# Attention with three score buffers instead of two, eight probability slots instead of four, and one wait for all of Q and K

### What is the reference?

```python
def _L0_attn_ref(x, W_qkv, W_o):          # x: (32, 2048, 1024), 16 heads of 64
    qkv = jnp.einsum('bsd,ed->bse', x, W_qkv)
    qkv = qkv.reshape(B, S, 3, H, dk).transpose(2, 0, 3, 1, 4)
    q, k, v = (qkv[0], qkv[1], qkv[2])
    ...
    q = _rope(q, positions)
    k = _rope(k, positions)
    scores = jnp.einsum('bhqd,bhkd->bhqk', q, k) / jnp.sqrt(jnp.float32(dk))
    causal = jnp.tril(jnp.ones((S, S), dtype=bool))
    scores = jnp.where(causal[None, None, :, :], scores, -jnp.inf)
    attn = jax.nn.softmax(scores, axis=-1)
    out = jnp.einsum('bhqk,bhkd->bhqd', attn, v)
    out = out.transpose(0, 2, 1, 3).reshape(B, S, H * dk)
    return jnp.einsum('bsd,ed->bse', out, W_o)
...
x = x + _L0_attn_ref(_layernorm(x, axis=-1), L0_attn_W_qkv, L0_attn_W_o)
x = x + _L0_ffn_ref(_layernorm(x, axis=-1), ...)
```

### Which lines change?

`pss` becomes one PSUM tensor of six banks, used as three buffers of 1024 columns; the two banks of `psq` are given back before `p2a`, so the stage still takes eight. `PT` has eight slots of 512 columns instead of four. The first scores of a sequence wait until all of Q and K are in `qkT`; before, the first scores of each head waited for that head's pair.

```diff
--- before.py
+++ after.py
@@ -235,10 +235,10 @@
                 qkT = self.sb(sc1, f"qkT{s}", [128, NH * S], BF16)
                 vsb = self.sb(sc1, f"v{s}", [128, NT * NH * 66], BF16)
                 self.p1(s, sc1, qkT, vsb)
+                scQ.close()
                 attnT = self.sb(scA, f"attnT{s}", [128, DC * S], BF16,
                                 side="right")
                 self.p2a(s, sc1, qkT, vsb, attnT)
-            scQ.close()
             with ExitStack() as sc2:
                 x1 = self.sb(sc2, f"x1_{s}", [128, NT * D], F32)
                 self.p2b(s, sc2, attnT, x1)
@@ -499,10 +499,11 @@
     def p2a(self, s, sc1, qkT, vsb, attnT):
         S, NQB = self.S, self.NQB
         with ExitStack() as sc:
-            PT = self.sb(sc, f"PT{s}", [128, 4 * 512], BF16)
+            PT = self.sb(sc, f"PT{s}", [128, 8 * 512], BF16)
             lrow = [self.sb(sc, f"lr{s}_{i}", [1, 512], F32) for i in range(2)]
             rb = [self.sb(sc, f"rb{s}_{i}", [64, 512], F32) for i in range(2)]
-            pss = [self.ps(sc, f"pss{s}_{i}", [128, 1024], F32) for i in range(2)]
+            pss6 = self.ps(sc, f"pss{s}", [128, 3072], F32)
+            pss = [pss6[:, i * 1024:(i + 1) * 1024] for i in range(3)]
             posb = [self.ps(sc, f"po{s}_{i}", [128, 512], F32) for i in range(2)]
             pso = posb
 
@@ -511,7 +512,7 @@
             def plan_pv(h, qb, i_hqb, K, exp_done, msk_done, js):
                 for j in js:
                     sigma = max(0, j - 4 * qb) * 128
-                    sl4 = j % 4
+                    sl4 = j % 8
                     wmask = msk_done.get(j, 0)
                     w_exp = exp_done[j // 2]
 
@@ -534,7 +535,7 @@
                          .then_inc(self.s_pvmm.h, 1)
                     self.add("tensor", _pv)
                     self.s_pvmm.inc()
-                    self.pt_free[j % 4] = self.s_pvmm.n
+                    self.pt_free[j % 8] = self.s_pvmm.n
 
             def plan_tail(h, qb, i_hqb):
                 w_pv = self.s_pvmm.n
@@ -577,13 +578,14 @@
                             j0, j1 = 2 * pl, 2 * pl + 1
                             gp = self.gpair
                             self.gpair += 1
-                            sl2 = gp % 2
+                            sl2 = gp % 3
                             w_free = self.pss_free[sl2]
                             qcol = (2 * (h // 2)) * S
                             kcol = (2 * (h // 2) + 1) * S
                             hb = 64 * (h % 2)
-                            w_head = (self.qkT_base + (2 * (h // 2) + 2) * NQB
-                                      if (qb == 0 and pl == 0) else 0)
+                            w_head = (self.qkT_base + NH * NQB
+                                      if (h == 0 and qb == 0 and pl == 0)
+                                      else 0)
 
                             def _smm(e, qb=qb, j0=j0, sl2=sl2, wf=w_free,
                                      qcol=qcol, kcol=kcol, hb=hb, wh=w_head):
@@ -612,7 +614,7 @@
 
                         newpend = []
                         for (pl, j0, j1, sl2, w_smm) in group:
-                            slot0 = j0 % 4
+                            slot0 = j0 % 8
                             w_pt = max(self.pt_free[slot0],
                                        self.pt_free[slot0 + 1])
 
@@ -633,7 +635,7 @@
                             for j in (j0, j1):
                                 if j >= 4 * qb:
                                     sigma = (j - 4 * qb) * 128
-                                    col = (j % 4) * 512 + sigma
+                                    col = (j % 8) * 512 + sigma
 
                                     def _msk(e, col=col, w=v_exp):
                                         e.wait_ge(self.s_exp.h, w)
```

### Where does the old version spend its time?

One profiled execution on the slowest core, in us unless ns is written; L12 is line 12 of the kernel. 1 busy time (PEld: TensorE's weight loads), 2 busy tenths in 40 slices (PEclk: granted clock), 3 DMA queues, 4 the chain that ended last, 5 costly groups with the idle time before them and its releaser, 6 DMA issues. The chain is left out here.

```text
span 6255.4 us, 47366 instructions; the slowest of 8 cores (6206.0 to 6255.4 us)
## 1 busy us (share of the span) xinstructions
PE 4258.7 (68%) x11412; PEld 1183.3 (19%) x11412; DVE 2246.9 (36%) x2561; ACT 1630.0 (26%) x1983; POOL 1415.0 (23%) x1736
## 2 busy tenths in 40 slices
PE   0166888885346788888336688888634678888843
PEld 0022111112112212112012211111201222121211
DVE  1244333334434333333434433333343443333344
ACT  0000444440000244442000044444000014444300
POOL 0027000002326400000341800000133450000033
PEclk9989555557569655556558955555656985555555
DMA  5410000001021000002021000000202100000101
GB/s 140 119 41 17 1 1 0 1 19 52 27 98 28 7 1 1 1 0 71 0 94 45 21 1 1 1 1 0 71 9 106 34 11 1 1 1 1 48 23 64
DMA packets 151776, 180.51 MB, mean 29 GB/s; under 512 B 89951, under 2 KB 110559, under 8 KB 151015
## 3 DMA queue, kind: packets, MB, share of 16 engines
q1 hardware_dynamic: 151532, 177.48, 9.1%
HBM read 133.41 MB, written 44.04 MB: 28 GB/s over the span
## 5 line engine op out<-in xcount | busy, mean ns | idle before, releaser
L623 ACT ACTIVATE PT<-pss,ecol_s 128x1024 bf16<-128x1024 f32 x1280 | 1355.6, 1110 | 1784.1 <-PE po L528 999.2
L560 DVE RECIPROCAL rb<-po 64x512 f32<-64x512 f32 x256 | 859.9, 3359 | 2144.8 <-PE po L550 2144.8
L595 PE MATMUL pss<-qkT 64*128 64x512 bf16 x2560 | 1247.9, 609 | 197.0 <-ACT PT L623 196.8
L528 PE MATMUL po<-PT,v 128*65 128x512 bf16 (+3 forms) x2560 | 1064.2, 569 | 23.5 <-POOL PT L640 22.9
L640 POOL TENSOR_SCALAR_AFFINE_SELECT PT<-PT 128x128 bf16<-128x128 bf16 x1024 | 274.8, 292 | 2884.1 <-ACT PT L623 2883.5
L550 PE MATMUL po<-lr,ones_s 1*64 1x512 f32 x512 | 495.0, 1068 | 238.0 <-ACT lr L543 238.0
L462 PE MATMUL psq<-u1T,wqk 128*128 128x512 bf16 x2048 | 481.2, 378 | 222.6 <-DVE t1b L475 222.6
L528 PEld LDWEIGHTS po<-PT,v 128*65 128x65 bf16 x2560 | 348.5, 161 | 848.5 <-issue 813.3
L862 PE MATMUL psz<-t,ones_s 128*1 128x512 f32 x256 | 225.4, 1034 | 368.1 <-DVE t L851 368.1
L595 PEld LDWEIGHTS pss<-qkT 64*128 64x128 bf16 x2560 | 209.3, 111 | 1403.0 <-issue 1402.0
L488 POOL TENSOR_TENSOR t2b<-qks,ropeB_s 128x512 f32<-128x512 f32 x256 | 324.6, 1268 | 648.6 <-DVE t1b L475 612.4
(11 more groups left out here) (94 smaller groups left out, 2033.0 us busy)
## 6 DMA issues: line engine op xcount, KB each, us to landing
xb<-x SPq DMA_DIRECT2D x64, 512.0 KB, 4.0
xr<-x SPq DMA_DIRECT2D x64, 512.0 KB, 3.9
out<-x2o SPq DMA_DIRECT2D x64, 512.0 KB, 2.6
wqk<-wqk_b SPq DMA_DIRECT2D x64, 256.0 KB, 3.0
cbuf_f<-wqk SPq DMA_DIRECT2D x16, 512.0 KB, 4.7
wvb<-wv_b SPq DMA_DIRECT2D x32, 256.0 KB
wob<-wo_b SPq DMA_DIRECT2D x32, 256.0 KB
wqk_b<-cbuf_b SPq DMA_DIRECT2D x16, 256.0 KB, 2.8
```

The lines of the kernel that those rows point to most:

```text
L528: e.matmul(pso[i_hqb % 2][0:65, sigma:512], vsb[:, j * NH * 66 + h * 66: j * NH * 66 + h * 66 + 65], PT[:, sl4 * 512 + sigma: sl4 * 512 + ...
L560: e.reciprocal(rb[sl][:, :], posb[sl][64:128, :])
L595: e.matmul(pss[sl2][:, (jj % 2) * 512: (jj % 2) * 512 + 512], qkT[hb:hb + 64, kcol + jj * 128: kcol + (jj + 1) * 128], qkT[hb:hb + 64, qco ...
L623: e.activation(PT[:, slot0 * 512: slot0 * 512 + 1024], pss[sl2][:, :], AF.Exp, bias=self.ecol[:, 1:2], scale=0.125) \
```

### How long did it take before?

| | us |
|---|---|
| time, median of 3 runs | 6236.03 (6231.24 to 6248.52) |
| the profiled execution, slowest core's span | 6255.4 |
| spans of the eight cores | 6206.0 to 6255.4 |
| TensorE matmul busy | 4258.7 (68%) |
| of that: scores, L595, x2560 | 1247.9 |
| of that: PV, L528, x2560 | 1064.2 |
| of that: broadcast of the sums, L550, x512 | 495.0 |
| ScalarE busy | 1630.0 (26%) |
| of that: exp, L623, x1280 | 1355.6 |
| VectorE busy | 2246.9 (36%) |
| GpSimd busy | 1415.0 (23%) |

### Faster or slower?

The kernel now needs 4.1% less time.

The change took the kernel from 6237.55 us (median of 10 runs, the earlier ones among them) to 5975.76 us (median of 9), ratio 0.959 with a 95% interval of 0.9568 to 0.9612: about 262 us less. The forecast was 5920 us.

A forecast was written before the change was run, and what follows sets the result against it. With the attention loop cut, TensorE's issue at half clock was to set the pace: 6236 us less 323 us for groups without a tail, plus 10 us for later starts, gives 5923, say 5920 us, range 5790 to 5990.

The forecast's parts named there:

- Both back edges: Attention loop: exp waits for PV, scores wait for exp; third score buffer and eight PT slots cut both, leaving TensorE's issue.
- 3.52 us per group: Attention groups without a tail: scores 1.81 us plus PV 1.71 us, 0.84 us less than 4.36; 384 groups gain 323 us.
- A group with a tail gains nothing: Attention groups with a tail, 256 of 640: PV to PV stays 5.88 us, without a wait that the change removes.
- The single wait for Q and K costs 2 to 3 us per sequence: Start of each attention stage: waiting for all of qkT costs an estimated 2 to 3 us, 10 us in all.
- The clock stays at half: TensorE in attention: granted clock stays 0.50, 1.2 GHz; longer stretches of the same matmuls should not lift it.
- the doubt about it: Attention clock: longer busy stretches might lift it to 2.4 GHz after all; chance 15 in 100.
- The rival of 5130 us: Attention: longer stretches lift the clock to 2.4 GHz, ScalarE sets the pace, about 5130 us; chance 15 in 100.
- a block of queries, put at 8.1 us: Attention at 2.4 GHz: on average 2.5 groups at 2.2 us plus about 2.6 us tail, against 12.4 us before.

### Why was the prediction right in its mechanism and high in its gain?

**What made the kernel faster.** Attention goes in groups of four key tiles: TensorE computes scores, ScalarE their exp into the probability slots `PT`, TensorE multiplies these with V (PV). In 256 of the 640 groups PV ends a block of queries, and a tail follows in which the row of sums is copied and broadcast. The kernel before ran a closed loop through the two engines: exp waited for PV to free a slot, the next scores waited for exp to free their buffer, and PV stood behind those scores. A group without a tail took 4.36 us, of which TensorE, at 1.2 GHz, needed 3.66 us. Opening the loop takes 0.70 us from each of the other 384 groups: 384 x 0.70 = 269 us. The traces bear it out stage by stage: on core 5 the time from the first PV to the output projection fell from 799.9, 799.0, 801.3 and 800.9 us in the four sequences to 731.2, 734.0, 731.8 and 731.3 us, 273 us in all. A later start of each attention stage takes back about 3.25 us per sequence, 13 us. That leaves 256 to 260 us; core 5's span fell by 258.1 us (6221.2 to 5963.1 us), the medians by 262 us.

**"Both back edges": one was enough.** The prediction spoke of three score buffers and eight slots together. Eight slots alone took 5971 us, three buffers with four slots 5981 us, both together 5976 us, all from a kernel before of 6235 to 6238 us. Slack at either edge opened the loop. The two parts don't add up; either is worth the whole. What sets the pace after either is TensorE's issue (a group every 3.66 us in all three), and further slack has nothing left to win there.

**"3.52 us per group": the term that was off.** For a group in the open loop the prediction took 1.81 us for four scores, from their start to the PV's, and 1.71 us for four PV, by subtracting an assumed drain of 0.2 us from their length. The scores' figure was read from start to start and was right. PV's was not: the next scores start 1.85 us after PV. The 0.2 us had no row behind them. The kernel before already showed four scores busy for 1.89 us with PV starting 1.81 us after them, an overlap of 0.08 us; the same for PV gives 1.84 us, 3.65 us per group and, with the prediction's other terms, 5973 us. The 0.14 us missed, times 384 groups, are 54 us, nearly all of the 56 us between forecast and measurement. It isn't drain within PV alone: with the scores contracted over 128 rows instead of 64, four PV gave way after 1.70 us at the same clock, so the 0.15 us belong to the turn from 128-row to 64-row matmuls, and 0.13 us of the scores' 1.81 us to the turn back. The Trainium skill, "TensorEngine Tiling (Array Packing)", Key Properties, says that changing the tiling mode drains TensorE; the two lengths fit that, with 0.28 us per group, though no trace shows the mode itself.

**"A group with a tail gains nothing": right.** From PV to PV across a tail it took 5.88 us before and 5.87 us after; TensorE's wait for the copied row of sums is unchanged (238.0 us before, 241.2 us after), since ScalarE's copy stands on the way to the broadcast in either kernel.

**"The single wait for Q and K costs 2 to 3 us per sequence": nearly.** It cost 3.23 to 3.41 us. With eight slots alone and the old waits, the stage's first PV came 10.36 us after the last projection's start, as before (10.38 us), against 13.63 us in the changed kernel. The third buffer needs the projection's banks and so that wait, and brings nothing that the slots don't; in total time the 13 us are lost in the spread of the runs (5955 to 6009 us with the slots alone, 5967 to 6008 us for the changed kernel).

**"The clock stays at half": right, and the doubt about it was worth having.** It stayed at 0.50, with TensorE busy 92% of the stage. The prediction's ground was a stretch of 5.6 us without a gap that had not lifted it; in the changed kernel a stretch of over 12 us (2510.01 to 2522.28, core 7) doesn't lift it either. The Trainium skill, "TensorE: Matmul & The Clock Gate", Part 1, says that sustained busy work releases the gate; this kernel's own trace contradicts that for these matmuls. Letting the scores use 128 rows instead of 64, which no longer computes this layer, lifted the clock to 0.88 in attention and brought the time down to 4986 us. The same edit in the kernel before lifted it to 0.83 with TensorE busy only 72% (5773 us, one run). And before attention, in the projection of Q and K with 128 rows, TensorE is busy 68% of a stretch of 38 us (560 to 598 us, core 1) at a clock of 1.00. So gaps are not what kept the clock at half in attention, and the edit of the scores lifted it. Whether that is by the rows that the scores fill or by the constant change of shape, which the edit removes as well, wasn't tried apart; nor was the part of the changed values.

**The rival of 5130 us.** It was that longer gapless stretches lift the clock to 2.4 GHz, and that ScalarE then sets the pace. That didn't come about. With the full-row scores the clock is mostly there, and that kernel took 4986 us; a block of queries, put at 8.1 us, took 488.8 / 64 = 7.6 us in the first attention stage, so the price of the clock was of the right size. At the higher clock the opened loop is worth more: 5773 us with it closed against 4986 us with it open, part of it from the clock itself (0.83 against 0.88).

### What carries over to other kernels?

Draw the loop of waits between engines before adding buffers, and cut the cheapest edge: here 4 KB per partition of probability slots would have done, without the third score buffer, its two banks and its wait. What the opened loop fell to here is the issue of TensorE, and such a figure is read from start to start across every kind of turn in the sequence, not from lengths less a guess. If TensorE shows half clock while it is busy, as here at 92%, try the shape of its matmuls before closing its gaps.

### What did the runs show of the hardware?

- The granted clock was 0.50 with 64-row scores alternating with 128-row PV, at 86% and at 92% busy, and 0.83 to 0.88 with 128-row scores, at 72% and 84% busy (468.07 of 650.00 and 386.90 of 460.00 us). In the projection of Q and K, 128 rows only, it was 1.00 at 68% busy (25.88 of 38.00 us).
- At 1.2 GHz four PV of 128 rows lasted 1.85 us up to a 64-row matmul and 1.70 us up to a 128-row one; four scores lasted 1.81 us and 1.68 us. A turn between the row shapes costs about 0.14 us; eight scores in a row gain no more from the 128 rows than four do (3.50 to 3.36 us).
